# Narrowing the last chunk of the hop and edge passes of a four-layer graph network to its two filled tiles

## The chip, the cores and the metric

One core of a Trainium2 chip. The metric is the device time of the kernel in microseconds, here the median of several runs.

## What is computed

Four graph layers with a pre-norm (layer norm, then ReLU) and a residual addition, on 50,000 nodes of 128 features and 12,500 edges sorted by their destination. The last two layers are the ones that the change touches. Cut to what matters:

```python
h = relu(layernorm(x)); x = x + edge_mlp_layer(h)      # the edge pass
h = relu(layernorm(x)); x = x + appnp(h, deg_isqrt)    # the hops

def edge_mlp_layer(h):
    m = concat(h[row], h[col]); m = relu(m @ Wm1 + bm1); m = relu(m @ Wm2 + bm2); m = m @ Wm3 + bm3
    agg = segment_sum(m, col) / max(count, 1)
    return h + relu(concat(h, agg) @ Wn1 + bn1) @ Wn2 + bn2

def appnp(h0, norm):
    h = h0
    for _ in range(10):
        h = segment_sum((h * norm)[src], dst) * norm * 0.9 + h0 * 0.1
    return h
```

## The kernel before

**Two kinds of work share the engines.** The passes go over the 12,500 edge slots (nodes that are the destination of an edge are computed per slot). Beside them runs the node stream, which takes all 50,000 nodes through the four layers as if they had no edge; in the end the results of the slots are scattered over its output. A tile is 128 slots (`P`), a chunk four tiles (`TPC`, `CH` = 512 columns), and a pass has `NCH` = 25 chunks. 12,500 edges fill 24 chunks and two tiles of the last (12,500 - 24 x 512 = 212). `tiles_in(c)` (line 776) lists the tiles of a chunk that hold edges; before the change the gathers alone go by it.

**The phases.** They run one after the other with a barrier between: prelude (sorting), layer passes, GCN passes, the edge pass (`edge_pass`, line 1995) and the ten hop passes (`hop_passes`, line 2213). In the trace the edge pass ends and the hops begin at about 2600 us.

**A hop pass.** For every chunk: POOL gathers its tiles from the table of the last pass (`gather`, line 2252, one indirect DMA a tile); PE transposes four tiles (`tv`, `turn`, line 2280); DVE makes a running sum along sorted edges with one scan of 512 columns (`run`, line 2303), which begins with the last column of the chunk before and is reset by the mask `follows`; PE transposes back (`tx`); DVE scales each tile and adds the residual (`row`, `mixed`, line 2311, four operations); SP stores the chunk (`store`). The first gather of the next pass waits for all 25 stores of this one (lines 2256 to 2258). In the tenth pass `output` (line 2325) takes the place of the store, and 98 scatters on POOL follow (`scatter`, line 2264), which also wait for the node stream's last store.

**The edge pass.** Per chunk: gather, transpose (`tv`), `vT` on ACT, then products of two or three matrices on PE with an ACT step after each (`ma` to `m3`, `qa` to `qd`), the scan (`run`) on DVE, its last column kept (`en`), the multiplication by the inverse degree (`sv`), three further products (`na`, `nb`, `up`) with ACT steps (`ra`, `rb`, `uT`), transposes (`tx`), two additions on DVE (`xa`, `x`), the layer norm (`st` to `xn`), the multiplication by the norm (`row`), a store and a tenth kept in `YT` (`c`). A product is two matmuls, each of which the trace shows as two passes (fp32).

**The order.** Each engine's instructions are in one queue, in an order fixed when the kernel is built. `Graph.order` (line 227) simulates the engines with the estimated costs in the graph (`edge_graph`, line 1952; `hop_graph`, line 2188) and takes, whenever an engine is free, the ready step with the smallest due time; hop steps have due times by pass and chunk (140 us a pass), the stream's by tick (56 ticks in the hops). `Steps.run` then issues in that order, with semaphore waits between engines.

Of the kernel before, what the change touches and what calls it, by code (L numbers as in the profile page):

```python
# [775 lines left out]
def tiles_in(c):  # L776

    return [t for t in range(TPC) if (c * TPC + t) * P < E]


def arrived(q, n):
# [1170 lines left out]
def edge_graph(stream, length):  # L1952

    g = Graph()
    for q in range(NCH):
        due = q * length / NCH
        for t in tiles_in(q):
            g.add(f"gv{t}", q, "pool", 1.3, due - 10, [("tv", q - EV)], 2.5)
        g.add("il", q, "sp", 0.06, due - 10, [("sv", q - EI)], 3.0)
        g.add("xl", q, "sp", 0.06, due - 5, [("xs", q - EX), ("xn", q - EX)], 3.0)  # L1960
        g.add("rl", q, "sp", 0.06, due - 5, [("store", q - ER), ("c", q - ER)], 3.0)
        g.add("tv", q, "pe", 0.5, due, [(f"gv{tiles_in(q)[-1]}", q), ("xa", q - 4)])
        g.add("vT", q, "act", 0.6, due, [("tv", q), ("mb", q - EH)])
        g.add("ma", q, "pe", 1.75, due, [("vT", q)])
        g.add("qa", q, "act", 0.7, due, [("ma", q), ("up", q - EA)])
        g.add("mb", q, "pe", 1.75, due, [("qa", q)])
        g.add("qb", q, "act", 0.7, due, [("mb", q)])
        g.add("mc", q, "pe", 1.75, due, [("qb", q)])
        g.add("qc", q, "act", 0.7, due, [("mc", q), ("nb", q - EB)])
        g.add("md", q, "pe", 1.75, due, [("qc", q)])  # L1970
        g.add("qd", q, "act", 0.7, due, [("md", q), ("tx", q - EB)])
        g.add("m3", q, "pe", 1.75, due, [("qd", q)])
        g.add("run", q, "dve", 1.27, due, [("m3", q), ("en", q - 1)])
        g.add("en", q, "dve", 0.1, due - 1, [("run", q)])
        g.add("sv", q, "dve", 0.69, due, [("en", q), ("il", q)])
        g.add("na", q, "pe", 1.75, due, [("sv", q)])
        g.add("ra", q, "act", 0.7, due, [("na", q)])
        g.add("nb", q, "pe", 1.75, due, [("ra", q)])
        g.add("rb", q, "act", 0.7, due, [("nb", q)])
        g.add("up", q, "pe", 1.75, due, [("rb", q)])  # L1980
        g.add("uT", q, "act", 0.6, due, [("up", q)])
        g.add("tx", q, "pe", 0.5, due, [("uT", q)])
# [5 lines left out]
        g.add("row", q, "dve", 0.6, due, [("xn", q)])  # L1988
        g.add("store", q, "sp", 0.06, due, [("row", q)], 2.6)
        g.add("c", q, "dve", 0.43, due, [("row", q), ("nb", q)])  # L1990
    stream_graph(g, stream, even_due(length, stream.ticks, STREAM_LEAD))
    return g


def edge_pass(nc, a, w, g, shared, stream_of, table, out_table, xd, length):

    YT, follows = shared["YT"], g["follows"]
    with Phase(nc) as ctx:
# [65 lines left out]
        @block.tensor  # L2064
        def _(pe):
            lo, hi = slice(0, P), slice(P, 2 * P)

            def turn(what, made, src):
                def step(q):
                    made(q)  # L2070
                    for t in range(TPC):
                        e = slice(t * P, (t + 1) * P)
                        ins = pe.transpose(bank(q)[:, e], src(q)[:, e], w["ident"][:])  # L2073
                    steps.mark(what, ins)
                return step

            def landed(q):
                pe.wait_ge(v_in[q % EV], arrived(q, EV))
                wait(pe, "xa", q - 4)

            def pair(what, made, w1, rhs, w2):

                def step(q):
                    wait(pe, made, q)
                    pe.matmul(bank(q)[:], w1, rhs(q), start=True, stop=False)
                    steps.mark(what, pe.matmul(bank(q)[:], w2, YT[:, span_of(q)], start=False, stop=True))
                return step

            def halves(what, made, wt, src, cols):
                def step(q):  # L2090
                    wait(pe, made, q)
                    for k in range(2):
                        ins = pe.matmul(bank(q)[:], wt[:, k, cols], src(q)[:, k, :], start=k == 0, stop=k == 1)
                    steps.mark(what, ins)
                return step

            A, B = (lambda q: mA[q % EA]), (lambda q: mB[q % EB])
            h, total = (lambda q: hT[q % EH][:]), (lambda q: mB[q % EB][:, 0, :])
            steps.run({
                "tv": turn("tv", landed, lambda q: V[q % EV]),  # L2100
                "ma": pair("ma", "vT", w["wm1"][:, 0, lo], h, w["wm1"][:, 1, lo]),
                "mb": pair("mb", "qa", w["wm1"][:, 0, hi], h, w["wm1"][:, 1, hi]),
                "mc": halves("mc", "qb", w["wm2"], A, lo),
                "md": halves("md", "qc", w["wm2"], A, hi),
                "m3": halves("m3", "qd", w["wm3"], B, slice(0, P)),
                "na": pair("na", "sv", w["wn1"][:, 1, lo], total, w["wn1"][:, 0, lo]),
                "nb": pair("nb", "ra", w["wn1"][:, 1, hi], total, w["wn1"][:, 0, hi]),
                "up": halves("up", "rb", w["wn2"], A, slice(0, P)),
                "tx": turn("tx", lambda q: wait(pe, "uT", q), lambda q: mB[q % EB][:, 1, :]),
                **stream_tensor(pe, stream)})  # L2110

        @block.scalar
        def _(act):
            def step(what, made, to, func, freed=None, **kw):
                def run(q):
                    wait(act, made, q)
                    if freed:
                        wait(act, freed[0], q - freed[1])
                    steps.mark(what, act.activation(to(q), bank(q)[:], func, **kw))
                return run  # L2120

            A = lambda k: lambda q: mA[q % EA][:, k, :]
# [15 lines left out]
        def _(dve):  # L2138
            def run_on(q):
                wait(dve, "m3", q)  # L2140
                wait(dve, "en", q - 1)
                if not q:
                    dve.wait_ge(zeroed, 1)
                steps.mark("run", dve.tensor_tensor_scan(mB[q % EB][:, 0, :], follows[:, span_of(q)], bank(q)[:],
                                                         end[(q - 1) % 2][:], ALU.mult, ALU.add))

            def keep_end(q):
# [9 lines left out]
            def add_h(q):  # L2157
                wait(dve, "tx", q)
                dve.wait_ge(r_in[q % ER], 16 * (q // ER + 1))
                steps.mark("xa", dve.tensor_tensor(hr[q % ER][:], bank(q)[:], hr[q % ER][:], ALU.add))  # L2160

            def add_x(q):
                wait(dve, "xa", q)
# [24 lines left out]
def hop_graph(stream, length):  # L2188
# [2 lines left out]
    Q3 = (HOPS - 1) * NCH  # L2191
    for q in range(HOPS * NCH):
        c, p = q % NCH, q // NCH
        due = q * length / NCH
        made = [("store", (p - 1) * NCH + j) for j in range(NCH)] if c == 0 and p else []
        for t in tiles_in(c):
            g.add(f"gv{t}", q, "pool", 1.3, due - 10, [("tv", q - HV), *made], 2.5)
        g.add("tv", q, "pe", 0.5, due, [(f"gv{tiles_in(c)[-1]}", q), ("row", q - 4)])
        g.add("run", q, "dve", 1.27, due, [("tv", q), ("run", q - 1), ("tx", q - HA)])
        g.add("tx", q, "pe", 0.5, due, [("run", q)])  # L2200
        g.add("row", q, "dve", 1.15, due, [("tx", q), ("store", q - HR), ("o", q - HR)])
        if p < HOPS - 1:
            g.add("store", q, "sp", 0.06, due, [("row", q)], 2.6)
        else:
            g.add("xl", q, "sp", 0.06, due - 10, [("o", q - HX)], 3.0)
            g.add("o", q, "dve", 1.1, due, [("row", q), ("xl", q)])
# [6 lines left out]
def hop_passes(nc, a, w, g, shared, stream_of, H, xd, length):  # L2213

    YT, follows = shared["YT"], g["follows"]
    with Phase(nc) as ctx:
# [61 lines left out]
        @block.tensor  # L2278
        def _(pe):
            def turn(q, src):  # L2280
                for t in range(TPC):
                    e = slice(t * P, (t + 1) * P)
                    ins = pe.transpose(bank(q)[:, e], src[:, e], w["ident"][:])  # L2283
                return ins
# [17 lines left out]
        def _(dve):  # L2302
            def run_on(q):
# [21 lines left out]
            def output(q):  # L2325
                c = q - Q3
                wait(dve, "row", q)
                dve.wait_ge(x_in[c % HX], 16 * (c // HX + 1))
                for t in range(TPC):
# [69 lines left out]
```

## Time and profile before

| | us |
|---|---|
| median of 3 runs | 4164.9 (4159.43 to 4166.71) |
| the profiled execution | 4162.68 |
| its span, first to last instruction | 4160.4 |

| engine | busy us | share of the span |
|---|---|---|
| PE | 3117.0 | 75% |
| DVE | 3054.2 | 73% |
| ACT | 2534.3 | 61% |
| POOL | 2516.1 | 60% |

The granted TensorE clock was 0.878 of full speed in the mean. The busy shares are means over phases with different limits; what bounds one phase is read from its own windows and waits. POOL's busy time counts the gathers' own spans, about 1.0 us each, not the time between two.

### The profile page before, as it was taken

Reading aid. Unit: us, or ns where it says so; the run is one execution under the profiler, and the core shown is the slowest. Engines: PE = TensorE matmul, PEld = TensorE weight load, DVE = VectorE, ACT = ScalarE, POOL = GpSimd, SP = SyncE. Lnnn points to the kernel's source line nnn. Section 1 sums busy time; section 2 is a strip of 40 time slices with the busy share of each in tenths; the row PEclk is TensorE's granted clock in tenths of the full one; section 3 lists DMA queues with packets and bytes.
Section 4 is the critical chain, followed back from the end, with each engine's and each line's share of the span. In section 5 each row is a group of like instructions: output and inputs, shape, how many; then the busy total and the mean of one; then the engine's idle time right before and its main releaser. Section 6 shows DMA issues by size and latency. Waiting matters only on the chain. (4 is left out here: it accounts for less than half of the span.)

```text
span 4160.4 us, 54651 instructions
## 1 busy us (share of the span) xinstructions
PE 3117.0 (75%) x14310; PEld 1853.0 (45%) x14310; DVE 3054.2 (73%) x10792; ACT 2534.3 (61%) x5181; POOL 2516.1 (60%) x2398
## 2 busy tenths in 40 slices
PE   5788887568898887677849998767777777777630
PEld 1445544335555554345524443444444444444420
DVE  6787877866777776778765544878888888888850
ACT  1577876598777755666836654656566656656500
POOL 2688641287676685777523320766766676677776
PEclk9899998789999997889879999888888988989855
DMA  2234434334454452123323321333333333333321
GB/s 77 69 110 105 123 104 163 106 104 148 146 160 146 137 167 72 52 54 113 127 66 101 102 88 56 123 105 110 121 107 110 111 116 104 114 118 109 106 81 41
DMA packets 277352, 444.23 MB, mean 107 GB/s; under 512 B 68134, under 2 KB 105176, under 8 KB 276787
## 3 DMA queue, kind: packets, MB, share of 16 engines
q1 hardware_dynamic: 204850, 321.10, 23.0%
q0 software_dynamic: 72192, 119.64, 10.7%
q8 instruction: 117, 1.92, 0.2%
q14 instruction: 193, 1.57, 0.1%
HBM read 222.39 MB, written 219.37 MB: 106 GB/s over the span
## 5 line engine op out<-in xcount | busy, mean ns | idle before, releaser
L2260 POOL DMA_INDIRECT hop_V<-hop_table,g_row x980 | 997.9, 1018 | 433.3 <-issue 321.7
L1499 POOL DMA_INDIRECT layer_V<-table,g_row x294 | 303.0, 1030 | 143.2 <-issue 86.3
L1795 POOL DMA_INDIRECT gcn_V<-table,g_row x294 | 306.7, 1043 | 119.5 <-issue 97.6
L2308 DVE TENSOR_TENSOR_SCAN hop_agg<-g_follows,hop_agg,hop_ps 128x512 f32<-128x512 uint8 x250 | 317.7, 1271 | 70.0 <-PE hop_ps L2283 69.5
L2321 DVE SCALAR_TENSOR_TENSOR hop_rows<-hop_ps,g_mix,YT 128x128 f32<-128x128 f32 x1000 | 278.4, 341 | 76.7 <-PE hop_ps L2283 76.2
L642 ACT ACTIVATE all_A_xn<-all_A_x,all_L_nm,all_L_rs 128x128 f32<-128x128 f32 x492 | 202.0, 483 | 173.0 <-DVE all_L_nm L723 171.0
L2283 PE MATMUL hop_ps<-w_ident,hop_V 128*128 128x128 f32 x1000 | 183.1, 314 | 156.0 <-DMA hop_V<-hop_table,g_row 155.5
L2283 PE MATMUL hop_ps<-w_ident,hop_agg 128*128 128x128 f32 x1000 | 191.7, 325 | 88.8 <-DVE hop_agg L2308 88.2
L2283 PEld LDWEIGHTS hop_ps<-w_ident,hop_V 128*128 128x128 f32 x1000 | 130.7, 159 | 227.4 <-DMA hop_V<-hop_table,g_row 206.7
L642 ACT ACTIVATE all_D_xn<-all_C_out,all_L_nm,all_L_rs 128x128 f32<-128x128 f32 x492 | 201.4, 483 | 18.1 <-DVE all_L_nm L723 18.1
L2283 PEld LDWEIGHTS hop_ps<-w_ident,hop_agg 128*128 128x128 f32 x1000 | 139.0, 166 | 163.2 <-DVE hop_agg L2308 144.5
L615 ACT ACTIVATE all_B_ex<-hop_all_psB,w_b_rel 128x512 f32<-128x512 f32 x100 | 68.5, 685 | 232.5 <-PE hop_all_psB L551 231.9
L2058 POOL DMA_INDIRECT edge_V<-table,g_row x98 | 101.0, 1030 | 175.6 <-PE edge_ps L2073 92.7
L642 ACT ACTIVATE all_E_o<-all_D_out,all_L_nm,all_L_rs 128x128 f32<-128x128 f32 x492 | 201.9, 488 | 6.6 <-DVE all_L_nm L723 6.6
L642 ACT ACTIVATE all_C_xn<-all_B_out,all_L_nm,all_L_rs 128x128 f32<-128x128 f32 x492 | 201.6, 486 | 0.0
L527 POOL TENSOR_TENSOR all_L_rs<-all_L_ve,w_power 128x16 f32<-128x16 f32 x32 | 95.1, 2970 | 173.8 <-DVE all_L_ve L713 161.7
L519 POOL DMA_INDIRECT all_A_x<-in_x,sort_src_c x100 | 106.2, 1062 | 94.8 <-DVE all_B_out L753 52.7
L854 POOL TENSOR_TENSOR edge_rs<-edge_ve,w_power 128x4 f32<-128x4 f32 x25 | 26.1, 1045 | 218.7 <-DVE edge_ve L841 218.5
L738 DVE TENSOR_SCALAR all_A_m<-all_A_ex 128x512 f32<-128x512 f32 x246 | 107.5, 437 | 58.7 <-ACT all_A_ex L615 57.4
L1486 POOL DMA_INDIRECT layer_sx<-in_x,g_dst x98 | 102.3, 1044 | 60.3 <-issue 60.3
L1539 PE MATMUL layer_ps<-layer_mean,layer_V 128*128 128x128 f32 x800 | 110.2, 282 | 33.5 <-issue 33.0
L696 DVE BATCH_NORM_STATS2 all_A_st<-all_A_x 128x6 f32<-128x128 f32 x492 | 105.9, 277 | 39.7 <-DMA all_A_x<-in_x,sort_src_c 22.6
(540 smaller groups left out, 9700.8 us busy)
## 6 DMA issues: line engine op xcount, KB each, us to landing
hop_table<-hop_rows SPq DMA_DIRECT2D x225, 256.0 KB
layer_mean<-mean SPq DMA_DIRECT2D x100, 256.0 KB
all_A_x<-in_x SPq DMA_DIRECT2D x98, 256.0 KB
out<-all_E_o SPq DMA_DIRECT2D x98, 256.0 KB
table<-pre_all_tap SPq DMA_DIRECT2D x75, 256.0 KB
table<-layer_em SPq DMA_DIRECT2D x75, 256.0 KB
hop_V<-hop_table,g_row POOLq DMA_INDIRECT x980
hop_table<-pre_all_tap SPq DMA_DIRECT2D x50, 256.0 KB
```

Source lines behind the costliest of these rows:

```text
L519: pool.indirect_dma_start(s.b["A_x"][k % AX][:, t * D:(t + 1) * D], None, s.a["x"], bass.IndirectOffsetOnAxis(index[:, n:n + 1], 0), bound ...
L642: ins = act.activation(to[:, e], x[k % len(x)][:, e], ACT.Relu, bias=b[stage + "_nm"][:, t:t + 1], scale=b[stage + "_rs"][:, t:t + 1])
L696: ins = dve.bn_stats(st[:, t, :], x[k % len(x)][:, t * D:(t + 1) * D])
L738: simple(f"{stage}_m{l}", lambda j: dve.tensor_scalar(m[:], ex[:], 1.0, -1.0, ALU.min, ALU.add), (f"{stage}_e{l}", 0))
L1486: pool.indirect_dma_start(sx[c % SX][:, t * D:(t + 1) * D], None, a["x"], bass.IndirectOffsetOnAxis(g["dst"][:, k:k + 1], 0), bounds_check ...
L1499: pool.indirect_dma_start(V[q % LV][:, t * D:(t + 1) * D], None, T[l], bass.IndirectOffsetOnAxis(index[:, k:k + 1], 0), bounds_check=slots ...
L1539: ins = pe.matmul(bank(u)[:, e], V[q % LV][:, e], mean[q % LM][:, e], start=True, stop=True)
L1795: pool.indirect_dma_start(V[q % GV][:, t * HG:(t + 1) * HG], None, T[4 + p], bass.IndirectOffsetOnAxis(g["row"][:, k:k + 1], 0), bounds_ch ...
L2260: pool.indirect_dma_start(V[q % HV][:, t * D:(t + 1) * D], None, table(p), bass.IndirectOffsetOnAxis(g["row"][:, k:k + 1], 0), bounds_chec ...
L2283: ins = pe.transpose(bank(q)[:, e], src[:, e], w["ident"][:])
L2308: steps.mark("run", dve.tensor_tensor_scan(agg[q % HA][:], follows[:, span_of(q % NCH)], bank(q)[:], before, ALU.mult, ALU.add))
L2321: ins = dve.scalar_tensor_tensor(out=rows[q % HR][:, e], in0=bank(q)[:, e], scalar=g["mix"][:, k:k + 1], in1=YT[:, span_of(c, t, D)], op0= ...
```

## The change

A new function `filled(c)` gives the number of columns of a chunk that hold edges: 512, and 256 for the last. In the edge pass the transposes, the products, the ACT steps after them, the scan and the addition `xa` work on that many columns, and in the hops the transposes (two instead of four), the scan, the scaled rows and, in the tenth pass, the output rows (two operations instead of four). Loads, stores, the layer norm, `sv`, `x`, `row` and `c` of the edge pass stay whole. In both graphs the cost estimates of these steps (and of the edge pass's `row`) are multiplied by `part` = `filled / 512`. 

```diff
@@ -778,6 +778,11 @@
+def filled(c):
+
+    return len(tiles_in(c)) * P
...
@@ -1953,39 +1958,39 @@
     for q in range(NCH):
-        due = q * length / NCH
+        due, part = q * length / NCH, filled(q) / CH
...
-        g.add("ma", q, "pe", 1.75, due, [("vT", q)])
-        g.add("qa", q, "act", 0.7, due, [("ma", q), ("up", q - EA)])
+        g.add("ma", q, "pe", 1.75 * part, due, [("vT", q)])
+        g.add("qa", q, "act", 0.7 * part, due, [("ma", q), ("up", q - EA)])
...
@@ -2068,7 +2073,7 @@
-                    for t in range(TPC):
+                    for t in tiles_in(q):
...
@@ -2082,15 +2087,17 @@
-                    pe.matmul(bank(q)[:], w1, rhs(q), start=True, stop=False)
-                    steps.mark(what, pe.matmul(bank(q)[:], w2, YT[:, span_of(q)], start=False, stop=True))
+                    pe.matmul(bank(q)[:, 0:filled(q)], w1, rhs(q)[:, 0:filled(q)], start=True, stop=False)
+                    steps.mark(what, pe.matmul(bank(q)[:, 0:filled(q)], w2, YT[:, span_of(q, 0, filled(q))], start=False,
+                                               stop=True))
...
-                        ins = pe.matmul(bank(q)[:], wt[:, k, cols], src(q)[:, k, :], start=k == 0, stop=k == 1)
+                        ins = pe.matmul(bank(q)[:, 0:filled(q)], wt[:, k, cols], src(q)[:, k, 0:filled(q)], start=k == 0,
+                                        stop=k == 1)
...
@@ -2116,7 +2123,7 @@
-                    steps.mark(what, act.activation(to(q), bank(q)[:], func, **kw))
+                    steps.mark(what, act.activation(to(q)[:, 0:filled(q)], bank(q)[:, 0:filled(q)], func, **kw))
...
@@ -2141,7 +2148,8 @@
-                steps.mark("run", dve.tensor_tensor_scan(mB[q % EB][:, 0, :], follows[:, span_of(q)], bank(q)[:],
+                steps.mark("run", dve.tensor_tensor_scan(mB[q % EB][:, 0, 0:filled(q)], follows[:, span_of(q, 0, filled(q))],
+                                                         bank(q)[:, 0:filled(q)],
...
@@ -2157,7 +2165,8 @@
-                steps.mark("xa", dve.tensor_tensor(hr[q % ER][:], bank(q)[:], hr[q % ER][:], ALU.add))
+                steps.mark("xa", dve.tensor_tensor(hr[q % ER][:, 0:filled(q)], bank(q)[:, 0:filled(q)],
+                                                  hr[q % ER][:, 0:filled(q)], ALU.add))
...
@@ -2191,19 +2200,19 @@
-        due = q * length / NCH
+        due, part = q * length / NCH, filled(c) / CH
...
-        g.add("run", q, "dve", 1.27, due, [("tv", q), ("run", q - 1), ("tx", q - HA)])
-        g.add("tx", q, "pe", 0.5, due, [("run", q)])
-        g.add("row", q, "dve", 1.15, due, [("tx", q), ("store", q - HR), ("o", q - HR)])
+        g.add("run", q, "dve", 1.27 * part, due, [("tv", q), ("run", q - 1), ("tx", q - HA)])
+        g.add("tx", q, "pe", 0.5 * part, due, [("run", q)])
+        g.add("row", q, "dve", 1.15 * part, due, [("tx", q), ("store", q - HR), ("o", q - HR)])
...
@@ -2278,7 +2287,7 @@
-                for t in range(TPC):
+                for t in tiles_in(q % NCH):
...
@@ -2305,7 +2314,9 @@
-                steps.mark("run", dve.tensor_tensor_scan(agg[q % HA][:], follows[:, span_of(q % NCH)], bank(q)[:], before,
+                n = filled(q % NCH)
+                steps.mark("run", dve.tensor_tensor_scan(agg[q % HA][:, 0:n], follows[:, span_of(q % NCH, 0, n)],
+                                                         bank(q)[:, 0:n], before,
...
@@ -2316,7 +2327,7 @@
-                for t in range(TPC):
+                for t in tiles_in(c):
```

The remaining lines of the diff do the same for the other steps: all of `tv`, `vT`, `ma` to `m3`, `run`, `na` to `tx` and `row` of the edge graph, `tv` and `o` of the hop graph, and the loop of `output`.

## Rows read from the trace of the kernel before

**Rows 1.** The page: costliest groups, hop gathers, scan and scaled rows.
```profile
L2260 POOL DMA_INDIRECT hop_V<-hop_table,g_row x980 | 997.9, 1018 | 433.3 <-issue 321.7
...
L2308 DVE TENSOR_TENSOR_SCAN hop_agg<-g_follows,hop_agg,hop_ps 128x512 f32<-128x512 uint8 x250 | 317.7, 1271 | 70.0 <-PE hop_ps L2283 69.5
...
L2321 DVE SCALAR_TENSOR_TENSOR hop_rows<-hop_ps,g_mix,YT 128x128 f32<-128x128 f32 x1000 | 278.4, 341 | 76.7 <-PE hop_ps L2283 76.2
```

**Rows 2.** Windows, one per end of pass: stretch, us, busy us (x), PEclk, DMA share, GB/s.
```profile
2730.60:2747.20 16.60, 10.59 (x55) 5.98 (x54) 16.48 (x65) 8.26 (x14) 0.04 (x1) 0.91 0.29 99
...
3736.30:3753.90 17.60, 12.14 (x67) 7.22 (x66) 16.54 (x60) 12.92 (x27) 0.03 (x1) 1.00 0.22 78
...
3882.90:3892.20 9.30, 5.89 (x37) 3.34 (x36) 8.71 (x36) 7.62 (x18) 0.04 (x1) 1.00 0.25 93
sum 127.60, PE 84.20 PEld 50.12 DVE 122.04 ACT 87.62 POOL 0.29; mean PE 9.36 PEld 5.57 DVE 13.56 ACT 9.74 POOL 0.03
```

**Rows 3.** Timeline of the first end of pass: start us, us, engine line op out<-in.
```profile
2729.58 1.00 POOL L2260 DMA_INDIRECT hop_V<-hop_table,g_row  x1 [0.30 <-issue]
...
2737.84 0.32 SPq L2236 DMA_DIRECT2D hop_table<-hop_rows  x1
...
2739.11 1.26 DVE L2308 TENSOR_TENSOR_SCAN hop_agg<-g_follows,hop_agg,hop_ps 128x512 f32<-128x512 uint8 x1
...
2740.43 0.66 PE L2283 MATMUL hop_ps<-w_ident,hop_agg 128*128 128x128 f32 x4 [0.67 <-DVE hop_agg L2308]
...
2740.87 0.86 DVE L696 BATCH_NORM_STATS2 all_E_st<-all_D_out 128x6 f32<-128x128 f32 x4
...
2743.32 1.09 DVE L2321 SCALAR_TENSOR_TENSOR hop_rows<-hop_ps,g_mix,YT 128x128 f32<-128x128 f32 x4
...
2744.43 0.32 SPq L2236 DMA_DIRECT2D hop_table<-hop_rows  x1
...
2747.16 0.99 POOL L2260 DMA_INDIRECT hop_V<-hop_table,g_row  x1 [16.59 <-DMA hop_table<-hop_rows]
```

**Rows 4.** Windows of the last 58 us of the edge pass.
```profile
2543.00:2571.00 28.00, 27.70 (x73) 12.52 (x71) 8.56 (x24) 10.89 (x18) 1.01 (x1) 1.00 0.05 19
2571.00:2601.50 30.50, 11.31 (x25) 4.31 (x26) 11.98 (x47) 7.70 (x17) 2.02 (x3) 0.82 0.11 43
```

**Rows 5.** Timeline of the edge pass's end and the first hop gather.
```profile
2583.74 1.98 PE L2093 MATMUL edge_ps<-edge_mA,w_wn 128*128 128x512 f32 x4 [0.78 <-ACT edge_mA L2119]
...
2594.04 0.32 SPq L2040 DMA_DIRECT2D hop_table<-edge_hr  x1
...
2601.50 1.07 POOL L2260 DMA_INDIRECT hop_V<-hop_table,g_row  x1 [10.27 <-POOLq L51]
```

**Rows 6.** Groups by form: the same operations at several widths.
```profile
L1611 DVE TENSOR_TENSOR_SCAN layer_carry<-g_cont,layer_carry,layer_ps 128x4 f32<-128x4 uint8 x100 | 21.5, 215 | 52.4 <-PE layer_ps L1539 51.6 <-issue 0.5
...
L1894 DVE TENSOR_TENSOR gcn_bU<-gcn_ps,gcn_own 128x128 f32<-128x128 f32 x75 | 20.8, 277 | 11.8 <-PE gcn_ps L1820 11.4
...
L2160 DVE TENSOR_TENSOR edge_hr<-edge_ps,edge_hr 128x512 f32<-128x512 f32 x25 | 17.1, 685 | 68.2 <-PE edge_ps L2073 68.1
...
L615 ACT ACTIVATE all_C_s<-hop_all_psC,w_iso_b 128x128 f32<-128x128 f32 x52 | 18.8, 362 | 0.9 <-PE hop_all_psC L574 0.4
...
L2119 ACT ACTIVATE edge_mA<-edge_ps,w_bn1e 128x512 f32<-128x512 f32 x50 | 34.2, 685 | 42.4 <-PE edge_ps L2086 42.4
...
L2073 PE MATMUL edge_ps<-w_ident,edge_mB 128*128 128x128 f32 x100 | 15.2, 274 | 0.8 <-ACT edge_mB L2119 0.8
...
L2093 PE MATMUL edge_ps<-edge_mA,w_wm 128*128 128x512 f32 x200 | 92.5, 593 | 0.3 <-ACT edge_mB L2119 0.3
```

**Rows 7.** Timeline of the last stream store, late transposes and the first scatter.
```profile
4002.78 0.34 SPq L492 DMA_DIRECT2D out<-all_E_o  x1
...
4020.21 1.11 PE L2283 MATMUL hop_ps<-w_ident,hop_agg 128*128 128x128 f32 x4 [2.25 <-DVE hop_agg L2308]
...
4022.74 1.02 POOL L2270 DMA_INDIRECT out<-YT,g_last  x1 [0.30 <-issue]
```

More of the change, by code:

```diff
@@ L1961, in edge_graph @@
         g.add("rl", q, "sp", 0.06, due - 5, [("store", q - ER), ("c", q - ER)], 3.0)
-        g.add("tv", q, "pe", 0.5, due, [(f"gv{tiles_in(q)[-1]}", q), ("xa", q - 4)])
-        g.add("vT", q, "act", 0.6, due, [("tv", q), ("mb", q - EH)])
-        g.add("ma", q, "pe", 1.75, due, [("vT", q)])
-        g.add("qa", q, "act", 0.7, due, [("ma", q), ("up", q - EA)])
-        g.add("mb", q, "pe", 1.75, due, [("qa", q)])
-        g.add("qb", q, "act", 0.7, due, [("mb", q)])
-        g.add("mc", q, "pe", 1.75, due, [("qb", q)])
@@ L1969, in edge_graph @@
[L1969 to L1973, printed above, removed]
+        g.add("tv", q, "pe", 0.5 * part, due, [(f"gv{tiles_in(q)[-1]}", q), ("xa", q - 4)])
+        g.add("vT", q, "act", 0.6 * part, due, [("tv", q), ("mb", q - EH)])
+        g.add("ma", q, "pe", 1.75 * part, due, [("vT", q)])
@@ new lines, in edge_graph @@
+        g.add("qa", q, "act", 0.7 * part, due, [("ma", q), ("up", q - EA)])
+        g.add("mb", q, "pe", 1.75 * part, due, [("qa", q)])
+        g.add("qb", q, "act", 0.7 * part, due, [("mb", q)])
+        g.add("mc", q, "pe", 1.75 * part, due, [("qb", q)])
+        g.add("qc", q, "act", 0.7 * part, due, [("mc", q), ("nb", q - EB)])
+        g.add("md", q, "pe", 1.75 * part, due, [("qc", q)])
+        g.add("qd", q, "act", 0.7 * part, due, [("md", q), ("tx", q - EB)])
+        g.add("m3", q, "pe", 1.75 * part, due, [("qd", q)])
@@ L1974, in edge_graph @@
+        g.add("run", q, "dve", 1.27 * part, due, [("m3", q), ("en", q - 1)])
         g.add("en", q, "dve", 0.1, due - 1, [("run", q)])
         g.add("sv", q, "dve", 0.69, due, [("en", q), ("il", q)])
[L1976 to L1981, printed above, removed]
@@ L1982, in edge_graph @@
-        g.add("tx", q, "pe", 0.5, due, [("uT", q)])
+        g.add("na", q, "pe", 1.75 * part, due, [("sv", q)])
+        g.add("ra", q, "act", 0.7 * part, due, [("na", q)])
+        g.add("nb", q, "pe", 1.75 * part, due, [("ra", q)])
+        g.add("rb", q, "act", 0.7 * part, due, [("nb", q)])
+        g.add("up", q, "pe", 1.75 * part, due, [("rb", q)])
+        g.add("uT", q, "act", 0.6 * part, due, [("up", q)])
+        g.add("tx", q, "pe", 0.5 * part, due, [("uT", q)])
         g.add("xa", q, "dve", 0.69, due, [("tx", q), ("rl", q)])
@@ L1987, in edge_graph @@
         g.add("xn", q, "act", 1.65, due, [("nm", q)])
-        g.add("row", q, "dve", 0.6, due, [("xn", q)])
+        g.add("row", q, "dve", 0.6 * part, due, [("xn", q)])
         g.add("store", q, "sp", 0.06, due, [("row", q)], 2.6)
@@ L2197, in hop_graph @@
             g.add(f"gv{t}", q, "pool", 1.3, due - 10, [("tv", q - HV), *made], 2.5)
-        g.add("tv", q, "pe", 0.5, due, [(f"gv{tiles_in(c)[-1]}", q), ("row", q - 4)])
-        g.add("run", q, "dve", 1.27, due, [("tv", q), ("run", q - 1), ("tx", q - HA)])
-        g.add("tx", q, "pe", 0.5, due, [("run", q)])
-        g.add("row", q, "dve", 1.15, due, [("tx", q), ("store", q - HR), ("o", q - HR)])
+        g.add("tv", q, "pe", 0.5 * part, due, [(f"gv{tiles_in(c)[-1]}", q), ("row", q - 4)])
+        g.add("run", q, "dve", 1.27 * part, due, [("tv", q), ("run", q - 1), ("tx", q - HA)])
+        g.add("tx", q, "pe", 0.5 * part, due, [("run", q)])
+        g.add("row", q, "dve", 1.15 * part, due, [("tx", q), ("store", q - HR), ("o", q - HR)])
         if p < HOPS - 1:
@@ L2205, in hop_graph @@
             g.add("xl", q, "sp", 0.06, due - 10, [("o", q - HX)], 3.0)
-            g.add("o", q, "dve", 1.1, due, [("row", q), ("xl", q)])
+            g.add("o", q, "dve", 1.1 * part, due, [("row", q), ("xl", q)])
             for t in tiles_in(c):
@@ L2328, in output @@
                 dve.wait_ge(x_in[c % HX], 16 * (c // HX + 1))
-                for t in range(TPC):
+                for t in tiles_in(c):
                     e, k = slice(t * D, (t + 1) * D), c * TPC + t
```

## The prediction, made before the changed kernel was run

> **What bounds the kernel now.** I read the groups of the page first, for the engine that no other work hides. The ten hop passes issue 980 gathers on POOL, each 1.0 us with 0.30 us ahead of it [rows 1, 3], so a pass of 98 takes about 129 us of gathers whatever the other engines do. Then what ends POOL's long stops: at the end of a pass it stands idle for 16.59 us until a stored chunk has landed [rows 3], for the first gather of a pass reads a table that all 25 stores of the last pass have filled. There are nine such ends. The view by windows gives each from the end of the last gather to the next pass's first: 9.3 to 17.6 us, 127.6 us in all, with DVE busy for 122.0 us of it and PE for 84.2 [rows 2] (the nine are 16.6, 12.6, 16.4, 11.0, 17.0, 15.7, 11.4, 17.6 and 9.3 us; the first, the longest, the shortest and the sum stand there). So the hop phase is POOL's gathers plus nine drains, and in a drain the engine without a hole is DVE. Third, one drain in order of time [rows 3]: the last gather starts at 2729.58 and ends at 2730.58, the last chunk's scan starts at 2739.11, its transposes at 2740.43, its scaled rows at 2743.32, the store leaves at 2744.43 and POOL goes on at 2747.16. The transposes are over at 2741.09; up to the rows DVE does work of the node stream, statistics of 0.86 us a stage among it. The store and what follows it, 2.7 us, stay as they are.
>
> The second place is the end of the edge pass. PE is busy 27.7 of 28.0 us at full clock up to 2571; behind that the last chunk runs alone, each step after the last, until its store at 2594.04 and the first hop gather at 2601.50 [rows 4, 5]. At the other end, the output scatters begin at 4022.74, 0.3 us behind the last gather, and no drain stands there [rows 7].
>
> **The change, part by part.** 12500 edges are 24 chunks of four tiles and one of two, so one chunk in 25 is halved on PE, ACT and DVE. Prices for half a tile come from two widths of the same operation. DVE's scan is 215 ns at 4 columns and 1271 at 512 [rows 1, 6], 2.08 ns a column: 256 columns fewer save 0.53 us. The scaled rows are four operations in 1.09 us, 0.34 alone [rows 1, 3], so they follow each other at 0.25 us and two fewer save 0.5. An addition on DVE goes from 277 ns at 128 columns to 685 at 512, and saves 0.27. ACT goes from 362 to 685 ns and saves 0.215. A matmul pass goes from 274 to 593 ns at full clock and saves 0.213, and a product of the edge pass has four passes [rows 5], so it saves 0.85 [rows 6]. Four transposes take 0.66 us [rows 3], 0.27 alone [rows 6]; they follow at 0.13, so two fewer save 0.26 at full clock and at most 0.56 where the four take 1.12 at half clock [rows 7].
>
> The sum for one drain: DVE 0.53 + 0.5 = 1.03 us. Two groups of transposes stand on the same chain, but the DVE row above says that DVE has other work while they run; the bounds are 1.03 (both hidden) and 1.03 + 2 x 0.56 = 2.15 (neither, at half clock). I take 1.03 + 0.26 = 1.3, one of two on the path at full clock, nearer the lower end since DVE is idle for only 5.6 us in nine drains [rows 2]. Nine drains give 11.7 us. What is late next is the store of chunk 23; in the drain of [rows 3] it left 6.6 us before the last one (at 2737.84), so it does not take over.
>
> The sum for the edge tail: from 2571 on the chain holds five products of the last chunk (4.25), four ACT steps (0.86), the scan (0.53), a transpose (0.26) and one addition (0.27): 6.2 us. Ahead of it PE has no hole, and the last chunk's first three products and its transposes cost it 3 x 0.85 + 0.26 = 2.8 us less. Together 9.0. I take 8.0: the normalisation of chunk 23 on ACT, four operations, comes closer to the last chunk's steps and may hold one back. Bounds 4.5 (the 2.8 us of PE's part is lost to it and 1.7 more) and 9.0.
>
> Costed at nothing: the shorter last chunk of the tenth hop pass, since 98 scatters, the earlier chunks' first, keep POOL busy behind the last gather [rows 7]; if that cover went, it would be worth 1.3 us more. Loads, stores, the statistics, the multiplication by the inverse degree and the multiplication by the norm keep their width. No wait is added. Gathers were two tiles wide there already.
>
> One thing moves besides. The planner orders all steps of a phase from the costs in the graph, and the halved costs shift it: the start of each pass moves against the node stream, so what stream work lies in each drain is drawn anew. The drains of before show what this is worth: the same hop work took from 9.3 to 17.6 us by what lay between [rows 2]. Their mean is 14.2, with a standard deviation of 3.1. A new draw of nine can move the mean by some 1.5 either way, 13.5 us in the sum. This is the largest unknown, and it has no sign that I can read from the profile.
>
> So: 11.7 + 8.0 = 19.7 us. From the profiled execution, 4162.7 us (span 4160.4 and 2.3 around it), that is 4143.0. The median of the runs is 2.2 above the profiled one: **4145 us**.
>
> The Trainium skill, page "Vector Engine (DVE) Microarchitecture Reference", section "Measured stream behaviour on trn2", puts built-in two-source operations at 1.04 ns a column plus about 75 ns. The addition agrees with that slope (1.06 here); the scan of this trace does not, with 2.08 ns. By the page's slope the cut in each drain would be 0.27 us smaller and the time 2.7 us longer over the ten scans concerned (nine drains and the edge tail); the two widths in the trace decide.
>
> **The rivals.**
>
> A. The order takes the gain back. If the stream's work in the drains grows by about 1.3 us each, the nine drains stay at 127.6 us, and of the edge tail's gain the order may eat a part: 4157 to 4165. For it: DVE is the busy engine in drains, and whatever the shorter steps free, the planner may fill with a stream step that then stands in the queue ahead of the rows. Against it: DVE's load in the hop phase falls by 10 x 1.03 us while nothing is added.
>
> B. The slower side. DVE works through its queue in order. A stream tick begins on it with statistics of four stages, 4 x 0.86 = 3.4 us [rows 3]. If the new order places such a burst ahead of the last scan or rows in every drain, over what it does now, a drain grows by 3.4 us: 9 x 3.4 - 19.7 = +10.9 us, 4176. It decides from a mean drain of 15.1 us on (12.9 + 19.7 / 9), and for 0.2% from 16.0. Drains of over 16.0 exist [rows 2]. For all nine to average that the phase between stream and pass would have to be bad each time, and the nine of before show no such lock.
>
> C. The clock. With half the columns PE is less busy in the drains and at the edge tail, and there it may drop from 2.4 to 1.2 GHz. Four transposes take 1.12 us at the low level against 0.66 [rows 3, 7]; the edge tail's products at 256 columns would then each cost what 512 cost before. That returns 4 x 0.85 = 3.4 us there and up to 0.5 us a drain, 4.5: 4153. Against it: the granted clock was 0.82 over the whole stretch from 2571 to 2601, with long waits of PE in it, and the product at 2583.74 still took 1.98 us, 0.43 a pass behind the first, as at full speed [rows 4, 5]. The Trainium skill, "TensorE: Matmul & The Clock Gate", section "What's actually happening", says that the default state is throttled and activity releases the throttle. By that rule this rival is possible; the trace, mostly at full clock in drains in which PE is idle a third of the time, leans against it.
>
> D. More than the sum. The draw of drains is favourable (a mean of 11.4 instead of 12.9): 13.5 us more, 4131. Here the node stream begins to limit it: the scatters also wait for the stream's last store, which left at 4002.78 and is in place within 3 us if it takes what the stores of the drains take, 17 us ahead of the first scatter [rows 3, 7]. A hop phase shorter by more than that only pays if the stream ends sooner too; DVE's lighter load could give it about 10 us.
>
> The change does what it says, as far as the code shows: every count of columns follows from the chunk number at build time. No rival there.
>
> **How the numbers follow.** Forecast (4137 to 4156) 0.60; A 0.14; B 0.06; C 0.06; D 0.14. The forecast's own range is 1.0 us a drain around 12.9. The range from D's edge to the beginning of A, 4129 to 4160, leaves out B and most of A. A measurement of this kernel can tell 0.2%, 8.3 us, from no change. Faster than 4156.6: forecast, C and D, 0.80. Within 0.2%: A, 0.14. Slower: B, 0.06.
>
> **What would show it.** In the profile of after: the nine drains sum to about 116 us (if over 122, the first part is wrong), the passes themselves still take 129 us each; in each drain the last scan is 0.74 us at 256 columns and the rows are two operations of 0.34. The tail of the edge pass is shorter, and the first hop gather stands near 2593.5 instead of 2601.5. The first scatter follows the last gather at once; a gap there would be D's limit. A sum of drains over 130 would make A or B true; transposes of 1.12 us in drains that showed 0.66, C. The prediction would be wrong as a whole if the phases ahead of the edge pass moved, which nothing here touches.

## The result and the profile after

| | before | after |
|---|---|---|
| median, us | 4163.2 (6 runs) | 4141.9 (6 runs) |
| ratio, 95% interval | | 0.9948, 0.9936 to 0.9961 |
| the profiled execution, us | 4162.68 | 4143.61 |
| its span, us | 4160.4 | 4141.6 |

The change saves 21.3 us in the median, 19.1 in the profiled executions; 19.7 was forecast. A second measurement, further down, gave a ratio of 0.9958. The page of after, its span and the groups that answer to [rows 1] (line numbers moved by the edit):

```profile
span 4141.6 us, 54543 instructions
L2269 POOL DMA_INDIRECT hop_V<-hop_table,g_row x980 | 1000.3, 1021 | 418.7 <-issue 307.7
L2318 DVE TENSOR_TENSOR_SCAN hop_agg<-g_follows,hop_agg,hop_ps 128x512 f32<-128x512 uint8 (+1 forms) x250 | 313.0, 1252 | 60.2 <-PE hop_ps L2292 59.7
L2332 DVE SCALAR_TENSOR_TENSOR hop_rows<-hop_ps,g_mix,YT 128x128 f32<-128x128 f32 x980 | 273.2, 342 | 71.4 <-PE hop_ps L2292 71.0
```

Gathers are as many and as long as before; the scan has a second form. The windows of the nine drains, columns as in [rows 2] (stretch, its length, busy us and counts of PE, PEld, DVE, ACT, POOL, then clock, DMA share and GB/s):

```profile
2724.70:2737.80 13.10, 10.11 (x50) 5.21 (x48) 12.75 (x50) 4.76 (x10) 0.03 (x1) 0.90 0.36 124
...
3716.60:3734.00 17.40, 10.79 (x53) 5.96 (x54) 16.71 (x69) 11.19 (x22) 0.00 (x0) 0.84 0.23 80
3863.80:3872.50 8.70, 6.38 (x37) 3.53 (x35) 7.67 (x34) 7.30 (x17) 0.05 (x1) 0.93 0.28 99
sum 112.90, PE 81.79 PEld 47.32 DVE 101.51 ACT 71.72 POOL 0.26; mean PE 9.09 PEld 5.26 DVE 11.28 ACT 7.97 POOL 0.03
```

They sum to 112.9 us instead of 127.6, and DVE is busy for 101.5 of them instead of 122.0. The first drain, which answers to [rows 3]:

```profile
2723.73 0.99 POOL L2269 DMA_INDIRECT hop_V<-hop_table,g_row  x1 [0.30 <-issue]
...
2733.18 0.73 DVE L2318 TENSOR_TENSOR_SCAN hop_agg<-g_follows,hop_agg,hop_ps 128x256 f32<-128x256 uint8 x1
2733.87 0.69 DVE L758 SCALAR_TENSOR_TENSOR all_C_out<-hop_all_psC,all_B_out 128x512 f32<-128x512 f32 x1
...
2733.97 0.44 PE L2292 MATMUL hop_ps<-w_ident,hop_agg 128*128 128x128 f32 x2
2734.47 0.60 DVE L2332 SCALAR_TENSOR_TENSOR hop_rows<-hop_ps,g_mix,YT 128x128 f32<-128x128 f32 x2
2734.99 0.68 DVE L753 TENSOR_TENSOR all_B_out<-hop_all_psB,all_A_x 128x512 f32<-128x512 f32 x1
2735.59 0.86 DVE L696 BATCH_NORM_STATS2 all_E_st<-all_D_out 128x6 f32<-128x128 f32 x4
...
2737.85 0.99 POOL L2269 DMA_INDIRECT hop_V<-hop_table,g_row  x1 [13.13 <-DMA hop_table<-hop_rows]
```

Scan and rows of the last chunk have their new lengths, 0.73 and 0.60 us. In this drain the larger step is another: before, four pieces of stream work lay between the scan and the rows; here only one does (0.69 us, line 758), and the other three (an addition, statistics and their aggregation) are behind the rows. The widths whose prices had been worked out from two others now occur themselves. DVE's groups by form:

```profile
L2318 DVE TENSOR_TENSOR_SCAN hop_agg<-g_follows,hop_agg,hop_ps 128x256 f32<-128x256 uint8 x10 | 7.3, 731 | 1.5 <-PE hop_ps L2292 1.5
...
L2168 DVE TENSOR_TENSOR edge_hr<-edge_ps,edge_hr 128x256 f32<-128x256 f32 x1 | 0.4, 425 | 5.0 <-PE edge_ps L2078 5.0
```

and ACT's:

```profile
L2126 ACT ACTIVATE edge_mA<-edge_ps,w_bm 128x256 f32<-128x256 f32 x2 | 0.9, 473 | 1.8 <-PE edge_ps L2091 1.8
```

The edge pass's end, in windows (PE's last full stretch, then the last chunk's chain) and in time, as [rows 4, 5]:

```profile
2536.00:2564.00 28.00, 27.53 (x72) 12.73 (x71) 7.53 (x21) 11.19 (x20) 1.01 (x1) 1.00 0.05 19
2564.00:2570.00 6.00, 4.74 (x22) 3.12 (x20) 4.81 (x21) 1.88 (x4) 1.01 (x1) 1.00 0.23 87
2570.00:2587.40 17.40, 7.04 (x15) 3.81 (x14) 8.02 (x33) 6.14 (x15) 2.01 (x2) 0.54 0.12 45
```

```profile
2568.99 1.13 PE L2099 MATMUL edge_ps<-edge_mB,w_wm 128*128 128x256 f32 x4 [0.56 <-ACT edge_mB L2126]
...
2571.20 3.19 ACT L869 ACTIVATE edge_hr<-edge_xr,edge_nm,edge_rs 128x128 f32<-128x128 f32 x8 [2.26 <-DVE edge_nm L850]
...
2572.89 1.06 PE L2091 MATMUL edge_ps<-YT,w_wn 128*128 128x256 f32 x2
...
2574.30 0.45 ACT L2126 ACTIVATE edge_mA<-edge_ps,w_bn1e 128x256 f32<-128x256 f32 x1
...
2577.44 2.07 PE L2099 MATMUL edge_ps<-edge_mA,w_wn 128*128 128x256 f32 x4 [0.56 <-ACT edge_mA L2126]
...
2587.38 0.32 SPq L2045 DMA_DIRECT2D hop_table<-edge_hr  x1
...
2594.84 1.07 POOL L2269 DMA_INDIRECT hop_V<-hop_table,g_row  x1 [10.27 <-POOLq L51]
```

At 2568.99 a product of 256 columns takes 1.13 us against 1.98 for 512 before. From 2570 on the granted clock is 0.54, and the last product of the chain takes 2.07 us: half the columns, half the clock. The first hop gather stands at 2594.84 instead of 2601.50, but 3.1 us of these 6.7 were there when the edge pass began (its first gather is at 2124.2 instead of 2127.3), in phases whose instructions are the same in both. The prediction had named a move of these phases as a sign of being wrong as a whole; it is the spread of single executions instead: the kernel before, profiled once more, has that gather at 2122.2. From that gather to the last store the edge pass takes 463.2 us against 466.7.

So the profiled difference, 18.8 us of span, is: 3.1 chance ahead of the edge pass, 3.5 the edge pass, 14.7 the drains, less 2.5 by which the ten passes' own gathers took longer (1295.9 against 1293.4). The last store to the first hop gather took 7.5 us in both.

### The profile page after: what moved, and what is told of

Read it like the earlier page. It is cut to its first block and busy times, and to the rows that moved or that the text cites. A ratio compares the mean times of both kernels' runs of the same rounds, so it can differ in the third digit from the quotient of the medians.

```text
span 4141.6 us, 54543 instructions
## 1 busy us (share of the span) xinstructions
PE 3095.2 (75%) x14266; PEld 1842.6 (44%) x14266; DVE 3046.0 (74%) x10770; ACT 2535.0 (61%) x5183; POOL 2520.3 (61%) x2398
## 5 line engine op out<-in xcount | busy, mean ns | idle before, releaser
L2318 DVE TENSOR_TENSOR_SCAN hop_agg<-g_follows,hop_agg,hop_ps 128x512 f32<-128x512 uint8 (+1 forms) x250 | 313.0, 1252 | 60.2 <-PE hop_ps L2292 59.7
L738 DVE TENSOR_SCALAR all_B_m<-all_B_ex 128x512 f32<-128x512 f32 x246 | 108.2, 440 | 47.6 <-ACT all_B_ex L615 47.4
```

The source lines that it names most:

```text
L738: simple(f"{stage}_m{l}", lambda j: dve.tensor_scalar(m[:], ex[:], 1.0, -1.0, ALU.min, ALU.add), (f"{stage}_e{l}", 0))
L2318: steps.mark("run", dve.tensor_tensor_scan(agg[q % HA][:, 0:n], follows[:, span_of(q % NCH, 0, n)], bank(q)[:, 0:n], before, ALU.mult, ALU ...
```

## The experiments

In each profile I read three things: the edge phase (first edge gather to last store), the sum of the nine drains, and whether the first scatter follows the last gather. The theory was that of the prediction: a fixed cut in each drain and at the edge tail, with an order that is drawn anew without a sign. Medians move by several us between sets of runs, so timed ratios stand against the runs of before on the same chip.

**How far one profiled execution can be read.** The kernel before, profiled once more.

> The kernel before, profiled once more, as a measure of the spread of one profiled execution. Theory (a profiled execution fixes the sum of the nine drains only to some 4 us, as the run with the edge pass alone changed suggests: 131.7 against 127.5 with the same hop passes): the sum lies between 124 and 132 us and the edge phase, from its first gather to its last store, at 466.7 us within 1 us. Rival (the sum is fixed within 1 us, and the edge pass alone made it longer): 126.5 to 128.5 us.

```profile
sum 132.00, PE 91.23 PEld 54.95 DVE 123.79 ACT 87.34 POOL 0.20; mean PE 10.14 PEld 6.11 DVE 13.75 ACT 9.71 POOL 0.02
```

132.0 us against 127.6, for the same instructions; the run below with the edge pass alone changed, whose hop passes are the same too, gave 131.7. The mean of the three is 130.4, and a single sum is good to some 2 to 4 us. The profile from which the prediction was made is the lowest of the three. The edge phase is firmer: 467.4 against 466.7 (467.2 in another run with the old edge pass).

**Width without order.** Both graphs keep the old costs, so that each engine's queue has the order of before:

```diff
-        due, part = q * length / NCH, filled(q) / CH
+        due, part = q * length / NCH, 1.0
```

> The narrow widths with the order of before: the graphs keep their old costs (part = 1). Theory (the cut stands on the path of each drain, at the end of a pass, whatever the order): the nine drains sum to 127.6 - 11.7 = 116 us and the first hop gather stands 6 to 8 us earlier, so about 4145 us. Rival (the gain of the drains came from the new order): drains stay near 124 us or above, only the edge tail is shorter, about 4153 us.

It was run twice.

> The narrow widths with the order of before, once more, since its first median (ratio 0.998) and its profiled execution (4146.8 us, drains 125.6) stood apart. Theory (width alone cuts 0.5 us a drain, less than half of DVE's 1.03, since in the old order DVE has stream work or a wait in the place that comes free): drains of 124 to 128 us against 130.4, the mean of three executions of the same hop passes, edge phase 463 us, ratio 0.997 to 0.998. Rival (the full 1.3 us a drain): 119 us, ratio 0.996 or less.

```profile
sum 125.50, PE 84.73 PEld 47.48 DVE 114.34 ACT 86.07 POOL 0.26; mean PE 9.41 PEld 5.28 DVE 12.70 ACT 9.56 POOL 0.03
```

```profile
sum 127.20, PE 86.10 PEld 49.62 DVE 116.15 ACT 89.33 POOL 0.23; mean PE 9.57 PEld 5.51 DVE 12.91 ACT 9.93 POOL 0.03
```

Ratios 0.9980 (0.9965 to 0.9995) and 0.9971 (0.9960 to 0.9982); edge phase 463.0 and 463.3 us. The drains' mean is 126.4 us, 4.0 under 130.4, so 0.45 us a drain where 1.3 was priced. DVE alone has 1.03 us less to do in each. The second expectation held, the first theory's 116 us did not. The sums show where the rest went: DVE is busy for 115.2 us in the nine drains (mean of the two) instead of 122.8 (mean of the three of before), but it is idle for 11.1 us instead of 7.6. Of the 9.3 us of work taken from it, 3.5 became waits and some 1.7 were filled by stream work. Which part of the new waits follows from which step was not separated.

**Order without width.** The graphs of the changed kernel, all chunks four tiles wide. Against the kernel before, its hop graph differs by:

```diff
     for q in range(HOPS * NCH):
...
-        due = q * length / NCH
+        due, part = q * length / NCH, filled(c) / CH
...
-        g.add("run", q, "dve", 1.27, due, [("tv", q), ("run", q - 1), ("tx", q - HA)])
+        g.add("run", q, "dve", 1.27 * part, due, [("tv", q), ("run", q - 1), ("tx", q - HA)])
```

> The new order with the old widths: the graphs of the changed kernel, all chunks four tiles wide on PE, ACT and DVE. Theory (the order is a new draw without a sign of its own): the drains sum to 113.0, as in the changed kernel, plus the 11.7 us of the cut = 125 us, within 3 us of before, and the time is 4158 to 4165 us. Rival (the order alone shortens the drains): they sum to 118 us or less, 4150 to 4154 us.

```profile
sum 121.30, PE 87.13 PEld 53.59 DVE 111.20 ACT 73.13 POOL 0.23; mean PE 9.68 PEld 5.95 DVE 12.36 ACT 8.13 POOL 0.03
```

The ratio is 0.9981 (0.9968 to 0.9994), 4154.0 us. The drains sum to 121.3, 9.1 under the mean of before, while the edge phase became longer, 470.4 us. That lies between the two forecasts (125, and 118 or less), in a single profiled execution: the order by itself shortened the drains, and by its sum more than the widths did by themselves, though in time the two kernels do not stand apart. DVE's busy time in the drains bears it out: 111.2 us against 122.8, with as much of scans and rows in it (50.0 against 49.3), so some 12 us of stream work left them. Most of it had stood ahead of the last scan: from the last gather's end to that scan the nine drains take 59.8 us, against 64.3, 69.7 and 67.6 with the order of before, while the stretch from the scan to the rows, which was so much shorter in the first drain, takes 25.1 against 25.5 to 27.2. It takes both to reach 113: with the order of after, the widths are worth 121.3 - 113.6 = 7.7 us (113.6 is the mean of 112.9, 112.5 and 115.4, three executions with the changed hop passes), against 4.0 in the old order; that difference is itself no larger than the spread of one execution.

**The edge pass alone.** `edge_graph` and `edge_pass` of after, the hops of before.

> Only the edge pass changed, widths and costs; the hop passes as before in instructions and order. Theory: the first hop gather stands at 2595 us instead of 2601.5, the nine drains sum to about 127.6 us as before, 4156.5 us. Rival (an earlier start of the hops is lost in the first passes, or the edge gain is part of the run to run spread): 4161 to 4165 us.

Edge phase 462.5 us, drains 131.7. The ratio, 0.9994 (0.9980 to 1.0009), can't tell a gain of 4 us from none; the phase can. Over the eight executions with the new widths and no filler in it (462.5 to 463.3, mean 462.8) against three of before (466.7 to 467.4, mean 467.1) the edge pass gained 4.3 us, not 8.

**Which engine's part.** Two kernels, both with the order of after. In the first the hop passes transpose four tiles again:

```diff
-                for t in tiles_in(q % NCH):
+                for t in range(TPC):
```

> The changed kernel with four transposes instead of two for the last chunk of a hop pass, both before and after the scan; order and all else as changed. Theory (one of the two groups of transposes is on the path at full clock, the other hidden): 9 x 0.26 = 2.3 us more than the changed kernel, 4144 us. Rival (both are on the path, partly at half clock): 5 to 10 us more, 4147 to 4152 us. Rival (DVE's queue hides both): no difference, 4142 us.

In the second the transposes stay narrow and DVE's scan, rows and output are whole:

```diff
-                n = filled(q % NCH)
+                n = CH
...
-                for t in tiles_in(c):
+                for t in range(TPC):
```

> The changed kernel with the hop scan, rows and output of the last chunk four tiles wide again, its transposes two wide, order and edge pass as changed. Theory (DVE's part of the cut, 1.03 us a drain, is what shortens a drain beside the order): drains sum to 119 to 124 us against 112.7 with all narrow and 121.3 with none, 4149 to 4153 us. Rival (PE's transposes carry the width's part): 113 to 117 us, 4144 us.

The sums, transposes whole, then DVE whole:

```profile
sum 116.60, PE 85.02 PEld 52.75 DVE 104.91 ACT 76.55 POOL 0.16; mean PE 9.45 PEld 5.86 DVE 11.66 ACT 8.51 POOL 0.02
```

```profile
sum 118.70, PE 81.22 PEld 48.00 DVE 111.14 ACT 72.74 POOL 0.25; mean PE 9.02 PEld 5.33 DVE 12.35 ACT 8.08 POOL 0.03
```

Against 113.6 with all narrow and 121.3 with none, the order being the same: 3.0 us for the transposes, 5.1 for DVE. The two add up to 8.1, and 7.7 was found, but each difference is near the spread of one execution. In time they don't stand apart: 0.9959 (0.9942 to 0.9975) and 0.9963 (0.9950 to 0.9977), against 0.9958 for the changed kernel; the second one's 4142.7 us is near the rival's 4144, while its sum of 118.7 lies between what theory and rival expected. How the width's part splits between PE and DVE stays open.

**The changed kernel again.**

> The changed kernel once more, on the chip and with the runs of before that the next two kernels share. Theory (width alone gave 0.2%, order alone 0.2%, each in another way): the ratio to before lies at 0.995 to 0.996, drains 111 to 117 us in the profile, edge phase 463 us. Rival (the first ratio was a lucky draw): 0.997 or above.

Ratio 0.9958 (0.9942 to 0.9974), drains 112.5, edge phase 462.7 us. The gain in time is 0.4 to 0.5%.

**If the order decides, ask for it.** The due times of both transposes, the scan and the rows of the last five chunks of a pass are moved ahead, shown for one of the four:

```diff
-        g.add("run", q, "dve", 1.27 * part, due, [("tv", q), ("run", q - 1), ("tx", q - HA)])
+        g.add("run", q, "dve", 1.27 * part, due - 100.0 * (c >= NCH - 5), [("tv", q), ("run", q - 1), ("tx", q - HA)])
```

> The changed kernel with the due times of the hop steps on PE and DVE (both transposes, scan, rows) 100 us earlier for the last five chunks of every pass, so that the planner takes them ahead of the node stream. Theory (a drain is as long as the stream's work on DVE that is queued inside it): drains sum to 95 to 105 us instead of 112.9, the passes stay at 129 us, about 12 us less than the changed kernel, 4130 us. Rival (the stream loses what the drains gain and its last store holds the scatters back): a gap ahead of the first scatter, 4138 to 4145 us.

```profile
sum 90.70, PE 64.41 PEld 37.83 DVE 86.18 ACT 43.43 POOL 0.23; mean PE 7.16 PEld 4.20 DVE 9.58 ACT 4.83 POOL 0.03
```

The first drain of this kernel:

```profile
2715.48 0.99 POOL L2269 DMA_INDIRECT hop_V<-hop_table,g_row  x1 [0.30 <-issue]
...
2719.52 0.74 DVE L2318 TENSOR_TENSOR_SCAN hop_agg<-g_follows,hop_agg,hop_ps 128x256 f32<-128x256 uint8 x1
2720.18 1.61 DVE L2332 SCALAR_TENSOR_TENSOR hop_rows<-hop_ps,g_mix,YT 128x128 f32<-128x128 f32 x6
...
2724.73 0.99 POOL L2269 DMA_INDIRECT hop_V<-hop_table,g_row  x1 [8.25 <-DMA hop_table<-hop_rows]
```

Ratio **0.9900** (0.9881 to 0.9918), 4118.0 us, twice what the change gave. The drains take 90.7 us, below what was expected, the shortest 8.0; DVE goes from the scan straight to the rows. The rival has its part too. The last gather, the last stream store and the first scatter:

```profile
3969.31 1.00 POOL L2269 DMA_INDIRECT hop_V<-hop_table,g_row  x1 [0.30 <-issue]
...
3971.12 0.34 SPq L492 DMA_DIRECT2D out<-all_E_o  x1
...
3973.94 1.01 POOL L2279 DMA_INDIRECT out<-YT,g_last  x1 [3.63 <-DMA out<-all_E_o]
```

POOL waits 3.63 us for the stream's last store, the limit that rival D named; it costs a small part of the 22.9 us by which the drains are shorter than 113.6. The same due times on the kernel before, with nothing narrowed:

> The kernel before, with all widths and costs as they were, and the same earlier due times for the last five chunks. Theory (the order decides most of a drain): drains of 110 to 118 us instead of 127.5, 4147 to 4153 us, half or more of what the change gave, without narrowing anything. Rival (only less work in the drain shortens it): 124 us or more, 4158 us or more.

```profile
sum 104.50, PE 71.49 PEld 42.42 DVE 96.99 ACT 40.72 POOL 0.25; mean PE 7.94 PEld 4.71 DVE 10.78 ACT 4.52 POOL 0.03
```

Ratio 0.9946 (0.9928 to 0.9965), 4141.7 us, and drains shorter than the 110 to 118 us that were expected: as much as the change itself, from an edit of four due times (here the scatters wait 5.3 us for the stream). With every operation as wide as before, this is the clearest sign that the order decides most of a drain's length.

**The clock at the edge tail.** PE gets matmuls that nobody reads, while it waits at the pass's end:

```diff
+            def busy(q, n):
+                if q == NCH - 1:
+                    for k in range(n):
+                        pe.matmul(stream.ps["A"][:, 0:256], w["ident"][:], w["wm1"][:, 0, :], start=True, stop=True)
...
+                    busy(q, {"m3": 3, "up": 1}.get(what, 0))
...
+                    busy(q, 1 if what in ("na", "nb") else 0)
```

> The changed kernel with idle PE time at the edge pass's end filled: behind m3 of the last chunk three matmuls of 256 columns into a stream bank that nobody reads, one behind each of na, nb and up. Theory (the clock fell there because PE had less to do, and that took back the cut of the last three products): these products take 1.1 us instead of 2.1, the clock from 2570 to the end is 0.8 or more instead of 0.54, the edge phase takes 460.0 us instead of 462.8, 4140 us. Rival (the ACT normalisation of chunk 23 ahead of ra and the chain through DVE decide): 462 us or more, no difference.

Its timeline, then the window from the scan's product to the last store:

```profile
2559.63 1.13 PE L2105 MATMUL edge_ps<-edge_mB,w_wm 128*128 128x256 f32 x4 [0.56 <-ACT edge_mB L2133]
2560.60 1.46 PE L2085 MATMUL edge_all_psA<-w_wm,w_ident 128*128 128x256 f32 x6
...
2561.84 3.19 ACT L869 ACTIVATE edge_hr<-edge_xr,edge_nm,edge_rs 128x128 f32<-128x128 f32 x8 [2.27 <-DVE edge_nm L850]
...
2563.05 0.59 PE L2096 MATMUL edge_ps<-YT,w_wn 128*128 128x256 f32 x2
...
2564.93 0.45 ACT L2133 ACTIVATE edge_mA<-edge_ps,w_bn1e 128x256 f32<-128x256 f32 x1
...
2567.13 1.13 PE L2105 MATMUL edge_ps<-edge_mA,w_wn 128*128 128x256 f32 x4
...
2575.88 0.32 SPq L2045 DMA_DIRECT2D hop_table<-edge_hr  x1
```

```profile
2558.00:2575.90 17.90, 8.62 (x34) 5.81 (x34) 9.71 (x47) 6.61 (x16) 3.02 (x3) 0.89 0.16 59
```

In the kernel before, the same window of the chain, from its last products to its last store, was this:

```profile
2577.60:2594.30 16.70, 6.61 (x16) 2.45 (x16) 5.96 (x23) 5.09 (x11) 1.01 (x1) 0.89 0.08 31
```

And in the first kernel with the narrow widths in the order of before, the last 17.4 us up to its last store:

```profile
2562.90:2580.30 17.40, 6.92 (x14) 3.82 (x14) 6.53 (x27) 4.71 (x11) 2.01 (x2) 0.52 0.12 45
```

With the filler the last product takes 1.13 us instead of 2.07, the clock is at 0.89 again, as before the change, and the edge phase takes 460.5 us, 2.3 less than the mean of 462.8. So the low clock cost these 2.3 us, and the filler brings them back. That the narrow widths let it fall is seen with the order held: 0.52 with them, 0.89 without. They are not the whole of it: with whole widths in the new order (the run on order without width) the products behind the scan ran at the low level too, 3.6 us instead of 2.0, and the next ones at full clock; the granted clock of its last 17.4 us was 0.79.

The rival has a part here. The product behind the scan ends at 2563.64, but the ACT step behind it starts at 2564.93, when ACT has done the normalisation of two chunks in one go (3.19 us from 2561.84). In the kernel before, that step started 0.04 us behind its product. This wait of 1.3 us the filler does not remove.

The timed ratio, 0.9933 (0.9921 to 0.9946), is lower than these 2.3 us explain; this kernel's drains (115.4) do not account for it, and the rest stays open.

> Both together: earlier due times for the last five chunks and the filler at the edge pass's end, on the changed kernel. Theory: the gains add, 4118 - 2.7 = 4115 us, drains 91 us. Rival (the hop phase now ends with the stream's last store, so an earlier hop start brings nothing): 4118 us; but the stream starts earlier by the same amount, so this is not expected.

Both edits together: 0.9899 (0.9885 to 0.9913), 4116.0 us, the lowest median of all, though in time it can't be told from 0.9900 without the filler. Its edge phase is 460.6 us and its drains 87.4.

## Why the prediction was right

The time, the sign and the range held: 4145 was forecast, 4141.9 and 4143.2 were measured. The places and the prices were right; how the total is made up was not, and that the sum came out so near is in part luck. By its own steps:

- **The places.** Right. The gain is in the nine drains and at the edge pass's end, the passes' gathers take 129 us as before, and the first scatter follows the last gather by 0.3 us. The gain of the tenth pass is nothing, as costed.
- **The prices of one operation.** Right: 731 ns for the scan (0.74 forecast), 0.60 us for two rows, 473 ns for ACT (470), 425 for the addition (418), 1.13 us for a product (1.98 - 0.85).
- **The cut of a drain, 1.3 us.** Wrong in size. In the old order the widths gave 0.45 us a drain, less than even the lower bound of 1.03. "The engine without a hole is DVE" was read from busy time, and what is freed in a queue with a fixed order is only gained if the next instruction is ready: there DVE's idle time in the nine drains rose from 7.6 to 11.1 us. In the new order they gave 0.86, by one execution with the old widths.
- **"It has no sign that I can read."** The larger error. A term put at nothing took some 9 of the 17 us that left the drains. It lay within the 13.5 us either way that had been named, which is why the range held. The halved costs reach the planner, and in the new order less stream work stands inside the drains (111.2 us of DVE against 122.8). Whether lower costs for the last chunk shorten drains as a rule, or this was a favourable draw, no run here shows: one pair of orders from costs was measured.
- **The edge tail, 8.0 us.** About half that, 4.3, under even the lower bound of 4.5. It had been costed as 9.0: 6.2 for the chain behind 2571 and 2.8 ahead of it. Behind: from the product that started at 2571.18 (2567.30 in the changed kernel) to the last store it took 22.9 us before and 20.1 after, 2.8 less. Of the missing 3.4 us, 2.1 are the clock: with the filler the same stretch takes 17.9. The other 1.2 are what had been named as a doubt, ACT's normalisation holding one step back. The doubt had been priced at 1.0 and the clock at nothing. Ahead: the stretch from the first gather to that product became shorter by 0.7 us in the profiled pair, by 1.7 between means (443.9, 444.5 and 444.4 us with the old widths, 442.4 to 443.2 in six executions with the changed edge pass). "Ahead of it PE has no hole" no longer held: PE is busy for 4.7 of the 6.0 us from 2564, where the last chunk's short products wait for their ACT steps.
- **Rival C**, the clock. It was right at the edge tail for the last three products, not for four: "the edge tail's products at 256 columns would then each cost what 512 cost before", with 2.07 us measured at a clock of 0.54 over 17 us. The 0.82 of before had been read as speaking against it, but as a mean over 30 us it misled: up to 2590, behind the last product, the clock was 1.00, and it was low only where PE had nothing left to do. PE's four passes a product were also twice as long there. The Trainium skill's rule ("TensorE: Matmul & The Clock Gate", section "What's actually happening"), that activity releases the throttle, is what the filler shows here. In the drains it is not seen to have cost much: the transposes of the first drain still ran at full clock, and the mean granted clock of all nine was 0.89 before (three executions) and 0.88 and 0.90 with the widths in the old order. It was 0.83 in the changed kernel; what that cost was not measured.
- **Rival A**, that the order takes the gain back, did not come; the order did the opposite in the drains. At the edge tail it would have, with whole widths: 470.4 against 467.1 us.
- **Rival B**, a burst of statistics in every drain, did not come. **Rival D**'s limit is real, but showed only in the kernels with earlier due times (drains of 104.5 us and less), not in those with 112.5 and more.

In sum the drains were taken too small (11.7 forecast, 16.8 found between the means, of which the widths in the old order are 4.0) and the edge pass too large (8.0 against 4.3): 19.7 forecast, 21.1 found in the profiles and 0.4 to 0.5%, 17 to 22 us, in time. Errors of opposite sign made the total look better than its terms.

## What to carry to other kernels

Where a planner fixes the order from costs, a change of cost is a change of order: run width and order apart before crediting either. A barrier that waits for a pass's last store makes the steps of its last chunks worth more than their due times say; moving these ahead was worth 0.5% here on the kernel before, for no less work, and together with the change 1.0%, some 0.6% of it on top of the change. And a product that is halved on an engine that is about to idle may lose its gain to the clock.

## What the runs showed of the hardware that I had not expected

Halving the moving columns at the edge pass's end went with a granted clock of 0.54 in the last 17.4 us (0.52 with the order of before kept), where it had been 0.89 in the last 16.7, and the last product took as long as a whole one had (2.07 against 1.98 us); 12 more matmul passes (six behind m3, two behind each of na, nb and up) brought it back to 0.89. And the sum of nine drains of one program differs by 4 us between executions although the order of every queue is fixed.
